# Weighted expert sums of a four-layer mixture-of-experts tower: VectorE products, GpSimd additions

**Profile.** One profiled execution on the slowest core, in us unless ns is written; L12 is line 12 of the kernel. 1 busy time (PEld: TensorE's weight loads), 2 busy tenths in 40 slices (PEclk: granted clock), 3 DMA queues, 4 the chain that ended last, 5 costly groups with the idle time before them and its releaser, 6 DMA issues.

```text
span 311.7 us, 7162 instructions; the slowest of 8 cores (304.3 to 311.7 us)
## 1 busy us (share of the span) xinstructions
PE 240.2 (77%) x2762; PEld 175.8 (56%) x2762; DVE 198.0 (64%) x601; ACT 166.9 (54%) x272; POOL 90.0 (29%) x98
## 2 busy tenths in 40 slices
PE   0374866969998967758897985788679899799793
PEld 0021333547667534333796783676359878687682
DVE  0020345749779999994726787796575744866775
ACT  1010121769877999989736654527245545446351
POOL 7000022258389842693020452010202000001010
PEclk9999999999999997977955897555558999999899
DMA  6999999920100483200313000000000000000000
GB/s 139 245 241 247 237 249 237 221 58 4 28 12 23 110 277 87 66 0 2 137 34 106 2 1 2 1 0 0 0 3 0 2 0 1 3 0 2 0 7 13
DMA packets 11537, 21.78 MB, mean 70 GB/s; under 512 B 7264, under 2 KB 8560, under 8 KB 10352
## 3 DMA queue, kind: packets, MB, share of 16 engines
q1 hardware_dynamic: 11216, 21.27, 27.5%
q10 hardware_dynamic: 288, 0.07, 0.1%
HBM read 19.88 MB, written 0.39 MB: 65 GB/s over the span
## 4 chain that ended last, share of the span: by engine, by line
PE 33%; DVE 26%; issue 7%; ACT 6%; POOL 4%; POOLq 0%; DVEq 0%; ACTq 0%
PE PS L1393 9%; DVE BIG L1070 5%; PE PS L1382 5%; DVE XT L1070 4%; PE PS L1126 3%; PE PS L497 2%; DVE HO L1436 2%; ACT XT L1105 2%; PE PS L1140 1%; ACT BIG L1411 1%; DVE XS L546 1%; PE PS L670 1%; DVE BIG L484 1%; PE PS L1169 1%; DVE BIG L466 1%
## 5 line engine op out<-in xcount | busy, mean ns | idle before, releaser
L1393 PE MATMUL PS<-p_w,BIG 128*128 128x128 f32 x352 | 62.0, 305 | 6.4 <-ACT BIG L1411 2.3
L1393 PEld LDWEIGHTS PS<-p_w,BIG 128*128 128x128 f32 x352 | 52.3, 212 | 10.9 <-ACT BIG L1411 8.0
L1411 ACT ACTIVATE BIG<-PS,p_b 128x256 f32<-128x256 f32 x88 | 40.2, 473 | 31.4 <-PE PS L1382 30.5
L1382 PE MATMUL PS<-XS,WSPLIT 128*128 128x256 f32 x176 | 43.6, 347 | 2.2 <-DVE XS L546 2.2
L1105 ACT ACTIVATE BIG<-BIG 128x1408 f32<-128x1408 f32 (+3 forms) x22 | 34.7, 1596 | 7.0 <-DVE BIG L1070 7.0
L1105 ACT ACTIVATE XT<-XT 128x1408 f32<-128x1408 f32 (+3 forms) x22 | 34.5, 1598 | 1.2 <-DVE XT L1070 1.1
L1382 PEld LDWEIGHTS PS<-XS,WSPLIT 128*128 128x128 f32 x176 | 29.7, 219 | 5.2 <-DVE XS L546 2.2
L1070 DVE TENSOR_TENSOR BIG<-p_w,PS 128x1024 f32<-128x1024 f32 (+4 forms) x32 | 32.2, 1046 | 0.4 <-PE PS L1126 0.4
L1070 DVE TENSOR_TENSOR XT<-p_w,PS 128x1024 f32<-128x1024 f32 (+4 forms) x29 | 30.0, 1075 | 2.2 <-PE PS L1126 2.2
L877 PE MATMUL PS<-IMAGES,p_rowmap 112*32 112x448 f32 x112 | 16.5, 718 | 17.5 <-DMA IMAGES<-in_x 17.5
L1070 POOL TENSOR_TENSOR XT<-p_w,WORK 128x640 f32<-128x640 f32 (+3 forms) x15 | 22.4, 1499 | 15.9 <-PE PS L1126 15.9
(11 more groups left out here) (255 smaller groups left out, 415.8 us busy)
## 6 DMA issues: line engine op xcount, KB each, us to landing
IMAGES<-in_x SPq DMA_DIRECT2D x7, 1568.0 KB, 22.3
p_w<-in_w SPq DMA_DIRECT2D x2, 1024.0 KB, 4.8
XT<-in_x SPq DMA_DIRECT2D x1, 1568.0 KB, 28.3
p_w<-in_w SPq DMA_DIRECT2D x2, 544.0 KB, 4.4
LNB<-XA SPq DMA_DIRECT2D x32, 32.0 KB, 6.1
p_w<-in_w SPq DMA_DIRECT2D x3, 256.0 KB, 3.9
p_w<-in_w SPq DMA_DIRECT2D x1, 512.0 KB, 3.7
p_w<-in_w SPq DMA_DIRECT2D x1, 288.0 KB, 4.0
```

What stands on the lines that cost most here:

```text
L1382: ins = nc.tensor.matmul(PS[:, ZBANKS[k % 3], 0:2 * GC], w1_part(n, low, c), XS[:, g, :], start=low == 0, stop=low == 1)
L1393: ins = nc.tensor.matmul(PS[:, YBANKS[Y_OF[k] % 2], block(j, P)], HB[:, k % 3, block(TI * (j % 2) + j // 2, P)], down_weights(n, c), start ...
L1411: nc.scalar.activation(HB[:, k % 3, :], PS[:, ZBANKS[k % 3], 0:2 * GC], GELU[n], bias=w[f"b1_{n}"][:, c:c + 1]).then_inc(s_hact, 1)
```

**Starting point.**

| what | before |
|---|---|
| time, median of 3 runs | 312.79 us (312.23 to 314.18) |
| time of the profiled execution: span of its slowest core, core 1 | 311.7 us |
| spans of the eight cores | 304.3 to 311.7 us |
| TensorE busy | 240.2 us, 77% |
| VectorE busy | 198.0 us, 64%, 601 instructions |
| ScalarE busy | 166.9 us, 54% |
| GpSimd busy | 90.0 us, 29%, 98 instructions |
| chain that ended last, by engine | TensorE 33%, VectorE 26%, ScalarE 6%, GpSimd 4% |

**Computes.**

```python
def moe(xf, W1, b1, W2, b2, combine, act):      # each layer's feed-forward part, all experts computed
    h = act(jnp.einsum('nd,edf->enf', xf, W1) + b1[:, None, :])
    y = jnp.einsum('enf,efd->end', h, W2) + b2[:, None, :]
    return jnp.einsum('ne,end->nd', combine, y)  # combine: zero but for each token's two experts

h = tok(x)                                       # Haar maps, resized, projected: 64 images x 64 tokens x 64
h = h + attn0(layernorm(h)); h = h + ffn0(layernorm(h))   # 8 experts, ffn0 ends in its own norm, gamma, beta
h = h + attn1(layernorm(h)); h = h + ffn1(layernorm(h))   # 8 experts, ffn1 adds the experts to its input
h = h + attn2(layernorm(h)); h = h + ffn2(layernorm(h))   # 8 experts of twice the width
h = h + attn3(layernorm(h)); h = h + ffn3(layernorm(h))   # 16 experts, ffn3 ends in its own norm, gamma, beta
return h
```

**Modification.** VectorE multiplies all outputs of a step with their combine weights in one tensor_tensor, the weights broadcast along the 64 columns, and writes to one of ten turns of 256 columns in WORK, a buffer whose last use was in the first layer's mixer. GpSimd adds the turn to the tokens, 128x128 for each expert. The bias is copied by VectorE into a turn and added by GpSimd. The last output-giving step of a group is summed as before, by VectorE, once GpSimd has added all else of that group. expert_down waits for the product, or for the last step's sums. The diff, with the hooks of layers 1 and 3, alike to those of layer 2, left out:

```diff
@@ -340,7 +340,8 @@
         s_awp, s_aw = sem("query_key_product"), sem("query_key_scaled")
         s_coef, s_zero = sem("mix_weights_ready"), sem("first_tokens_cleared")
         s_up, s_hact, s_down = sem("expert_up"), sem("expert_activated"), sem("expert_down")
-        s_scaled = sem("expert_added")
+        s_weighed, s_closed, s_summed = sem("expert_weighed"), sem("last_expert_added"), sem("weighed_added")
+        WEIGHED = WORK[:, :].rearrange("p (turn n) -> p turn n", n=TJ * P)
         LNAMES = ("stats", "var", "rstd", "out")
         fin = {x: sem(f"finish_{x}") for x in LNAMES}
         fin2 = {x: sem(f"finish2_{x}") for x in LNAMES}
@@ -1386,7 +1387,7 @@
             n, g, c = STEPS[k]
             pe.wait_ge(s_hact, k + 1)
             if k >= 2:
-                pe.wait_ge(s_scaled, TJ * OUTPUTS_BEFORE[k - 1])
+                outputs_taken(pe, k - 1)
             start = n != 2 or c % 2 == 0
             stop = n != 2 or c % 2 == 1
             for j in range(TJ):
@@ -1417,24 +1418,93 @@
         def combine_weights(n, g):
             return IMGS[:, TJ * g:TJ * g + TJ, :] if n == 0 else route_views(n, g)[0][6]
-        def expert_scale(v, k):
+        def closes(k):
             n, g, c = STEPS[k]
-            for i, (o, e) in enumerate(OUTPUTS_AT[k]):
-                v.wait_ge(s_down, k + 1)
-                if e == 0:
-                    if n == 0:
-                        v.wait_ge(s_imgs, 2)
-                        v.wait_ge(own_base, 1)
-                    else:
-                        v.wait_ge(route[n]["split"], g + 1)
-                        if n == 1:
-                            v.wait_ge(s_based, g + 1)
-                for j in range(TJ):
-                    if e > 0:
-                        v.wait_ge(s_scaled, TJ * (o - 1) + j + 1)
-                    acc = summed(n, g)[:, j, :]
-                    nc.vector.scalar_tensor_tensor(out=acc, in0=PS[:, YBANKS[Y_OF[k] % 2], block(2 * j + i, D)], scalar=combine_weights(n, g)[:, j, e:e + 1],
-                                                   in1=acc, op0=ALU.mult, op1=ALU.add).then_inc(s_scaled, 1)
+            return c == NCH[n] - 1
+
+        def outputs_taken(pe, before):
+            done = [k for k in range(before) if OUTPUTS_AT[k]]
+            if done:
+                if closes(done[-1]):
+                    pe.wait_ge(s_closed, TJ * sum(len(OUTPUTS_AT[k]) for k in done if closes(k)))
+                else:
+                    pe.wait_ge(s_weighed, sum(not closes(k) for k in done))
+
+        def weighed_items():
+            items, thread = [], {t: [] for t in range(SLOTS)}
+            for n, g in BLOCKS:
+                thread[AT[n, n, g][LENGTH[n] - 1] + 1].append(("bias", n, g))
+            for t in range(SLOTS):
+                items += thread[t]
+                k = STEP_IN.get(t - DOWN_AFTER)
+                if k is not None and OUTPUTS_AT[k] and not closes(k):
+                    items.append(("step", k))
+            adds = [len(OUTPUTS_AT[x[1]]) if x[0] == "step" else 1 for x in items]
+            return {x: (m, sum(adds[:m])) for m, x in enumerate(items)}, [sum(adds[:m]) for m in range(len(items) + 1)]
+
+        WEIGHED_AT, ADDS_BEFORE = weighed_items()
+
+        def weighed_turn(v, item):
+            m, _ = WEIGHED_AT[item]
+            if m >= 10:
+                v.wait_ge(s_summed, ADDS_BEFORE[m - 9])
+            return WEIGHED[:, m % 10, :]
+
+        def adds_of(n, g):
+            return max(before + (len(OUTPUTS_AT[x[1]]) if x[0] == "step" else 1) for x, (_, before) in WEIGHED_AT.items()
+                       if (STEPS[x[1]][0:2] if x[0] == "step" else x[1:]) == (n, g))
+
+        def expert_weigh(v, k):
+            n, g, c = STEPS[k]
+            if not OUTPUTS_AT[k]:
+                return
+            if OUTPUTS_AT[k][0][1] == 0:
+                if n == 0:
+                    v.wait_ge(s_imgs, 2)
+                else:
+                    v.wait_ge(route[n]["split"], g + 1)
+            v.wait_ge(s_down, k + 1)
+            bank, e, count = YBANKS[Y_OF[k] % 2], OUTPUTS_AT[k][0][1], len(OUTPUTS_AT[k])
+            if closes(k):
+                v.wait_ge(s_summed, adds_of(n, g))
+                closed = TJ * sum(len(OUTPUTS_AT[x]) for x in range(k) if closes(x))
+                for i in range(count):
+                    for j in range(TJ):
+                        if i > 0:
+                            v.wait_ge(s_closed, closed + j + 1)
+                        acc = summed(n, g)[:, j, :]
+                        nc.vector.scalar_tensor_tensor(out=acc, in0=PS[:, bank, block(2 * j + i, D)], scalar=combine_weights(n, g)[:, j, e + i:e + i + 1],
+                                                       in1=acc, op0=ALU.mult, op1=ALU.add).then_inc(s_closed, 1)
+            else:
+                turn = weighed_turn(v, ("step", k))
+                weights = combine_weights(n, g)[:, :, e:e + count].unsqueeze(3).broadcast_to([P, TJ, count, D])
+                of = PS[:, bank, 0:TJ * P].rearrange("p (j i d) -> p j i d", i=2, d=D)[:, :, 0:count, :]
+                nc.vector.tensor_tensor(turn[:, 0:TJ * count * D].rearrange("p (j i d) -> p j i d", i=count, d=D), of, weights, ALU.mult
+                                        ).then_inc(s_weighed, 1)
+
+        def expert_add(p, k):
+            n, g, c = STEPS[k]
+            if not OUTPUTS_AT[k] or closes(k):
+                return
+            p.wait_ge(s_weighed, sum(1 for x in range(k + 1) if OUTPUTS_AT[x] and not closes(x)))
+            add_weighed(p, n, g, ("step", k), len(OUTPUTS_AT[k]))
+
+        def add_weighed(p, n, g, item, count):
+            if n == 0:
+                p.wait_ge(own_base, 1)
+            elif n == 1:
+                p.wait_ge(s_based, g + 1)
+            else:
+                p.wait_ge(route[n]["split"], g + 1)
+            m, before = WEIGHED_AT[item]
+            turn = WEIGHED[:, m % 10, 0:TJ * count * D].rearrange("p (j i d) -> p j i d", i=count, d=D)
+            for i in range(count):
+                if before + i > 0:
+                    p.wait_ge(s_summed, before + i)
+                nc.gpsimd.tensor_tensor(summed(n, g), summed(n, g), turn[:, :, i, :], ALU.add).then_inc(s_summed, 1)
+                added[0] = before + i + 1
+
+        added = [0]
         def bias_pe(pe, n, g):
@@ -1447,16 +1517,11 @@
         def bias_dve(v, n, g):
             b = ring.wait_filled(v, ("bias", n, g))
-            if n == 0:
-                v.wait_ge(own_base, 1)
-            if n == 1:
-                v.wait_ge(s_based, g + 1)
-            v.wait_ge(s_scaled, emitted[0])
-            nc.vector.tensor_tensor(summed(n, g), summed(n, g), PS[:, b, 0:GC].rearrange("p (j e) -> p j e", e=D), ALU.add
-                                    ).then_inc(ring.drain(("bias", n, g)), 1)
-            ring.wait_drained(v, ("bias", n, g))
-
-        emitted = [0]
+            nc.vector.tensor_copy(weighed_turn(v, ("bias", n, g))[:, 0:GC], PS[:, b, 0:GC]).then_inc(ring.drain(("bias", n, g)), 1)
+
+        def bias_pool(p, n, g):
+            ring.wait_drained(p, ("bias", n, g))
+            add_weighed(p, n, g, ("bias", n, g), 1)
         def a0_pe(pe, g):
             yield 4
@@ -1473,11 +1538,15 @@
             yield 6
             bias_dve(v, 0, g)
+        def a0_pool(p, g):
+            yield 6
+            bias_pool(p, 0, g)
+
         def finish_dve(v, m, n, g):
             hg, xg = tiles(HO, g), tiles(XO, g)
             yield 3
-            v.wait_ge(s_scaled, TJ * (OUTPUTS.index((n, g, NE[n] - 1)) + 1))
+            v.wait_ge(s_closed, TJ * sum(len(OUTPUTS_AT[k]) for k, x in enumerate(STEPS) if closes(k) and x <= (n, g, NCH[n])))
             stats_head(v, fin, m, g, hg if n in (1, 2) else xg)
             if n in (0, 3):
                 v.wait_ge(fin["var"], m + 1)
...
@@ -1852,15 +1920,15 @@
             XPS = a2_buffers(g)[0]
             yield 1
             ring.wait_drained(p, ("x", 2, g))
+            p.wait_ge(s_summed, added[0])
             for b in range(2):
                 ins = nc.gpsimd.memset(tile3(XPS[64:128, b, :])[:, :, 0:1], 0.0)
             ins.then_inc(s_zero, 1)
             p.wait_ge(s_zero, g + 1)
             yield 11
             twice_normed(p, lnm[2], g, LNS)
+            yield 18
+            bias_pool(p, 2, g)
         def wide(g):
             turned, masked = (H_COLUMNS, XA_COLUMNS)[g], SQ[:, 16 * g:16 * g + 16, :].rearrange("p j e -> p (j e)")
...
@@ -2038,18 +2107,19 @@
                 for thread in running:
                     thread.run(t)
                 if t - DOWN_AFTER in STEP_IN:
-                    expert_scale(v, STEP_IN[t - DOWN_AFTER])
-                    emitted[0] = TJ * OUTPUTS_BEFORE[STEP_IN[t - DOWN_AFTER] + 1]
+                    expert_weigh(v, STEP_IN[t - DOWN_AFTER])
                 if SPLIT_FROM[2] <= t < SPLIT_FROM[2] + 5:
                     split_expert_of_2(v, 3 + t - SPLIT_FROM[2])
                 if t == SPLIT_FROM[2] + 5:
                     setup_dve(v)
```

(8 more changed lines are left out.)

**Outcome.** Change in run time: +3.4%.

The changed kernel takes 324.7 us (median of 4 runs, 324.18 to 326.53) beside 313.49 us for the kernel before in the same runs. The ratio is 1.0336, 95% interval 1.0291 to 1.0381 (it is not the quotient of the two medians); the medians differ by 11.2 us. The profiled execution spans 322.9 us on its slowest core, core 7; the eight cores span 316.1 to 322.9 us.

The account below looks back on a forecast made before the run. The prediction took TensorE to bound the kernel from about 168 us on. From 312.8 us it took 3.2 us of gain and gave back 0.7 us, reaching 310.3 us, range 304 to 317 us.

Parts of the forecast that it names:

- That the kernel is bound by TensorE, and little of what VectorE is spared is on the path: From about 168 us on TensorE bounds the kernel; VectorE, busy 11 to 16 of each 20 us, is mostly off the path.
- 15 forecast: VectorE's work falls by about 15 us: 58 pairs of sums save 0.2 us each, six larger ones 0.55 us each.
- The 3.2 us of gain: Four tenths of 8 us of sums in the chain of waits: 5 us into HO and 3 us into XO.
- The prices of products and additions: VectorE's products of 128x128 take 286 ns, of 128x256 about 0.42 us; GpSimd's additions take 458 ns each.
- GpSimd as an engine busy 1 to 6 of each 20 us, so that 36 us more fit: GpSimd gains 70 additions and 8 of the bias, about 36 us, while busy 1 to 6 of each 20 us there.
- 0.7 us given back at closings and deviations: Eight closing steps wait for GpSimd's previous addition, and inverse deviations stand behind additions on GpSimd; together these cost only 0.7 us.
- The strongest way to slower: Over some ten hand-overs, GpSimd's queued additions delay normalizations and SBUF contention slows both engines, ending at 318 us.

**Why the prediction was wrong.**

The forecast was 310.3 us, 304 to 317 us, with slower by over 1% at 0.22. Measured were 324.7 us beside 313.5, slower by 3.4%.

**The main cause** is GpSimd's in-order queue in layer 0. GpSimd's program holds eight weight splits of 730 ns, placed where it used to have nothing to do, the first of them waiting for ScalarE. The change put layer 0's additions behind them. VectorE's closing sum of the first group then waited 4.6 us for the last addition, TensorE's down projection 4.2 us for the closing sum, and in the mean of the cores 5.4 of the 10.4 us that are lost from the first expert step to the last are lost inside layer 0. With the splits alone moved behind layer 0 its steps lost 0.8 us; with the additions issued a slot later besides, and the splits moved to layer 2, they lost nothing; with the splits left in place and the additions a slot later, the wait grew from 4.7 to 6.2 us and the loss to 6.5 us. With the change in layer 0 alone the kernel took 321.7 us, with it in layers 1 to 3 alone 319.1 us, beside 313.8 us for the kernel before. The Trainium skill, page "PSUM — Partial Sum Buffer", section "Engine vs sequencer instructions", calls the queues of ScalarE, VectorE and GpSimd strict FIFO; the trace agrees, as a 0.46 us addition whose product VectorE had ready at 177.13 us began at 180.35 us, behind 3.6 us of splits.

**The second cause** is the same queue in front of the inverse deviations, about 3 us in layers 2 and 3. At the norm of layer 3's first group the statistics were ready at 271.20 us and the deviation began at 272.43, behind an addition that waited for its own product; before the change it began after 0.08 us. Issuing the additions one slot later took the whole 3.2 us of layers 2 and 3 away, with the same instructions. Much of these 3.2 us is TensorE's clock: it stood at 0.50 for 7.3 us from layer 2's second group on, which at half speed is up to 3.6 us of work, an estimate, and for 0.4 us before the change. The one core whose clock did not fall there lost 1.6 us in that part (57.5 us in place of 55.9), the seven others 1.9 to 4.4 us. With the additions later the low clock there lasted 2.6 us, all of it in the last group. What stays open is the 1.8 us between layer 0 and layer 2, and why one thin stretch is followed by a fall and another is not: with 3.76 of 5 us busy it fell, with 3.71 of 5 us in the kernel with the additions a slot later it did not.

Point by point:

- *That the kernel is bound by TensorE, and little of what VectorE is spared is on the path*: held. VectorE's busy time fell by 11.7 us, against 15 forecast (the instructions that the change left alone took 1.5 us more in sum on core 7), and where nothing else disturbed, a group gained at most about half a microsecond (with the additions a slot later layer 2's first group took 13.5 us in place of 13.9, and layer 3 34.7 in place of 35.2 where the clock did not fall). The 3.2 us of gain were too many.
- *The prices of products and additions*: right. Products 287 and 414 ns for 286 and 420, additions 456 to 462 ns for 458.
- *GpSimd as an engine busy 1 to 6 of each 20 us, so that 36 us more fit*: this is the step that failed first. They fit in sum. But idle time of an in-order engine is not free time: 8.99 us of it was a wait at the head of the queue for ScalarE, with 5.5 us of splits behind, exactly where layer 0's additions came due. The forecast set a step of TensorE, 1.5 us, against product plus addition, 0.75 us. That compared two mean rates and left out all else in the queue; and in layer 0 the steps come every 0.68 us and additions in a row start every 0.62 us, so a backlog of several us is not worked off within a group of eight steps.
- *0.7 us given back at closings and deviations*: the term of the sum that was mis-sized. It measured 5.4 us in layer 0, and 5.0 us net behind it.
- *The strongest way to slower*, an addition and its wait for the product in front of the normalizations, and the two engines slowing one another in SBUF, 318 us: this mechanism was real in both halves. The first half is the second cause above. Of the second, the layer norm's sum of two SBUF tiles took 361 ns in the mean in place of 293, and beside a long row of splits 0.74 us in place of 0.29, while a reduction out of PSUM kept its 0.28 us. The 1.5 us that VectorE's unchanged instructions took more in the changed kernel bound what this can have cost there; how much of it lay on the path was not tested. The forecast gave slower by over 1% only 0.22, and the splits were not in it.

On the SBUF half, the Trainium skill, page "SBUF — State Buffer", section "Who interferes with whom", says that VectorE and GpSimd share one pair of ports as an exclusive lock, that a VectorE instruction with two SBUF inputs contends with GpSimd's reads, and that tensor_reduce never does. The trace agrees in kind: 0.29 to 0.74 us for the one, 0.28 unchanged for the other, which here reads PSUM.

**What to carry to other kernels.**

Before work is moved to an engine that looks idle, read its queue in order of time at the places where the new work comes due: what stands there, what that waits for, and who will now wait behind it. A cost in a queue is found by order, not by busy shares. When a consumer needs two things of one in-order engine, issue the one whose inputs are ready first; here a change of order alone was worth 3 us in layers 2 and 3 and cost 1 us in layer 0, and work that is needed late, such as the weight splits, must leave the places where the new work is urgent.

**What the runs showed that was not expected.**

VectorE's scaling of 128x64 out of SBUF took 0.70 us instead of 0.27 us beside an unbroken row of GpSimd's 728 ns splits, as long as one of them, and PSUM-sourced instructions of the same length in the same row were not slowed. Filling an idle stretch of GpSimd (8.6 us) with those splits therefore cost 1.3 us on the path, though no engine waited for a split.

An addition of 128x128 on GpSimd took 458 ns and one of 128x2 206 ns; the inverse deviation (a power) of 128x2 took 700 ns. So an addition of a 64th of the columns still took 45% of the time, and 78 such additions filled 16 us.
